# Two graph attention layers on eight cores: guard sums of the last part four tiles sooner, finish steps at other tiles, the last normalisation on VectorE

## The chip, the cores and the metric

The kernel runs as one program on the eight cores of one Trainium2 chip, with no exchange between them. The metric is the device time in microseconds (us) of the slowest core; each core's span runs from its first to its last instruction. TensorE is called PE in the profile, VectorE DVE, ScalarE ACT, GpSimd POOL, SyncE SP.

## What is computed

Two graph attention layers over 4096 nodes with 64 features share a 4096 x 4096 adjacency; each is followed by a residual and a layer normalisation:

```python
def layer(values, s, d, adj):                # s: one number per query, d: one per key
    e = leaky_relu(s[:, None] + d[None, :])  # slope 0.2
    e = where(adj > 0, e, -9e15)
    return softmax(e, axis=1) @ values

x1 = layernorm(x + elu(layer(entities, x @ W0 @ a1, entities @ W0 @ a2, adj) + x))
x2 = layernorm(x1 + elu(layer(x1 @ W1.T, x1 @ W1.T @ a1, x1 @ W1.T @ a2, adj)))
```

The output is x2. Each core returns 512 of its rows.

## The kernel before, in words

Every core computes the first layer for all 4096 queries, in eight groups of 512 (groups 0 to 7 in the order of the program; `G` is 8), and the second layer for its own 512 queries, which are group 5 of the first layer. A group is 32 tiles of 128 keys (`T`). The second layer is the last part, n = 8; its 32 tiles are split at tile 24 (`SPLIT`) in two halves, `FIRST` and `LAST`, each with its own guard and its own accumulator. One tile is a step with five pieces on three engines, linked by semaphores:

- DVE, `score_step` (L863): a bank of PSUM becomes a masked score, 128 keys x 512 queries. There are five banks, so DVE can be five tiles ahead of ACT.
- PE, `fill` (L1228): adds the row u, the height of each query, to that bank. fill(k) waits for score(k).
- ACT, `exp_step` (L556): the exponential, into one of 20 buffers.
- PE, `use` (L1246): multiplies the probabilities with the values into an accumulator, four tiles at a time (`use_quad`).
- PE, `count` (L1259): sums the probabilities for the denominators, four tiles at a time.

The row u comes from a guard, an upper estimate of each query's largest score. `guard_sums` (PE, L1201) multiplies the adjacency with weights that ACT makes from the keys (`make_weights1`, L547); ACT copies the sums (`keep_sums`, L610); PE turns them (`turn_sums`, L1219); DVE makes heights of them in a chain of ten small instructions (`guard`, L791 to L846), which ends with `u_wide` (L840); PE spreads this over the partitions (`spread_u`, L1325) and ACT copies it (`keep_u`, L582). The first fill of a group or of a half waits for that copy. `guard` is a generator: `next(guards)` makes one piece of the chain, so the loop over tiles says how many pieces stand behind which score.

The results of a group are finished two groups later, beside other tiles. POOL does `attend` (L410 to L425: divide, residual, elu, with ACT's exponential `exp_neg`, L614, in the middle), then, two groups after the group itself, `normalise` (L432 to L438), `make_keys` and `add_keys`; in between DVE makes the row sums (`sum_rows`, L1070), each of which waits for POOL's product and is waited for by POOL's next step. POOL also issues the loads of the adjacency (`load`, L358), one group's 4 MB between `attend` and `normalise`. For the own group POOL makes one product more, for the own queries in the second layer, and DVE one row sum more, three offsets and a diagonal (`own_queries_row`).

Everything is ordered by hand. Each engine's program is a loop over tiles with comparisons such as `if jt == EXP_NEG_AT`; the constants at the head of `two_attention_layers` are the tile numbers. PE's loop goes by eight tiles in groups 0 to 7 and by four in the last part: fills, products, fills, counts, with other work between them (`beside`, and in the last part the comparisons in the loop itself). A line number is that of the kernel before; from ACT's part on the changed kernel has the same lines one or two lower.

After the last tile the two halves are joined (`join_parts`), and `finish` normalises: DVE makes rows and means, ACT the squares (`square_last`, L627), DVE the variance (`spread_var`, L948), POOL its power -1/2 (`take_power`, L501), DVE the result, one of four tiles at a time (L1060).

## Time and profile before

| | us |
|---|---|
| time, three runs | 363.47, 362.57, 363.38 (median 363.38) |
| time of the profiled execution | 363.97 |
| its span, slowest core (core 0) | 361.7 |
| spans of the eight cores | 356.0 to 361.7 |
| busy on core 0: PE, DVE, ACT, POOL | 310.1, 281.1, 212.4, 170.4 |
| share of the span: PE, DVE, ACT, POOL | 86%, 78%, 59%, 47% |

The profile is of core 0. Times in a timeline are us from the start of its span; a row gives the start, the length, engine, line and operation, what it writes and reads, how many instructions it stands for, and in brackets the idle time of that engine before it and who ended it. In a row of a stretch, the engines' busy times stand with the number of instructions, then the granted clock of TensorE as a share of 2.4 GHz (1.00 or, at 1.2 GHz, 0.50; a number between is a mean over the stretch), the DMA engines' busy share and GB/s. Matmuls overlap in PE's pipeline, so the length of a row can reach over the start of the next. In the table of this core the groups start about every 31.8 us from group 2 on, and the last part's scores start at about 303 us.

### The profile page before, as it was taken

The page shows a single profiled execution, that of the slowest core. Times are in us where ns is not written, and L with a number is a line of the kernel's source. Part 1 is how long each engine was busy: PE and PEld are TensorE (multiplying, and loading weights), DVE is VectorE, ACT ScalarE, POOL GpSimd, SP SyncE. Part 2 cuts the span into 40 slices and gives each one's busy share as a digit, 9 for nine tenths or more (in the row PEclk, how much of TensorE's full clock was granted, in tenths as well). Part 3 has the DMA queues.
Part 4 walks back from the last instruction along what each step waited for, and adds up shares of the span by engine and source line. Part 5 has one row for each costly group of instructions (what it writes and reads, how often), then busy time and mean ns, then how long its engine had stood idle before and what let it go on. Part 6 is the DMA issues. An engine that isn't in the chain of part 4 may idle for free.

```text
span 361.7 us, 5590 instructions; the slowest of 8 cores (356.0 to 361.7 us)
## 1 busy us (share of the span) xinstructions
PE 310.1 (86%) x1938; PEld 90.7 (25%) x1938; DVE 281.1 (78%) x541; ACT 212.4 (59%) x377; POOL 170.4 (47%) x250
## 2 busy tenths in 40 slices
PE   3341498799999999999999999999999899987990
PEld 2100122122222322322232232223222222322340
DVE  2690298288879699789879978997999889787624
ACT  0020255369568676776867667676778655575542
POOL 8860000020347456847675584846556575732001
PEclk9999999899999999999999999999999999999896
DMA  7999999999999993998599399800000000000000
GB/s 156 176 178 181 202 175 174 169 171 181 172 166 176 162 168 70 158 165 148 84 156 162 80 169 155 144 1 2 0 3 0 0 3 0 2 0 0 3 0 15
DMA packets 5995, 37.28 MB, mean 103 GB/s; under 512 B 720, under 2 KB 1104, under 8 KB 1744
## 3 DMA queue, kind: packets, MB, share of 16 engines
q0 software_dynamic: 4608, 33.56, 56.4%
q1 hardware_dynamic: 1360, 3.38, 3.6%
q8 instruction: 15, 0.25, 0.3%
q14 instruction: 12, 0.10, 0.1%
HBM read 70.35 MB, written 0.13 MB: 195 GB/s over the span
## 4 chain that ended last, share of the span: by engine, by line
PE 52%; DVE 18%; issue 12%; DMA 9%; POOL 4%; ACT 2%; another core or an unknown queue 1%; POOLq 0%; DVEq 0%; ACTq 0%
PE acc L1246 24%; PE sums L1259 12%; DVE score L863 12%; DMA edges<-in_adj_dram 9%; PE score L1228 7%; PE sums L1201 3%; PE acc L1219 2%; PE acc L1201 1%; ACT probs L556 1%; DVE u_whole L832 1%; PE acc L1280 1%; DVE heights L821 1%; DVE heights L825 1%; DVE u_wide L840 1%
## 5 line engine op out<-in xcount | busy, mean ns | idle before, releaser
L863 DVE SCALAR_TENSOR_TENSOR score<-s_row,nd_col,edges 128x512 f32<-128x512 f32 x288 | 222.7, 820 | 31.2 <-ACT probs L556 29.7
L556 ACT ACTIVATE probs<-score,d_col 128x512 f32<-128x512 f32 x288 | 182.2, 688 | 87.9 <-PE score L1228 87.7
L1246 PE MATMUL acc<-probs,values 128*64 128x512 f32 x576 | 143.4, 617 | 0.0
L1259 PE MATMUL sums<-probs,den_ones 128*9 128x512 f32 x576 | 70.7, 603 | 0.0
L1228 PE MATMUL score<-u_rows,ones_b 32*128 32x512 bf16 x288 | 52.3, 395 | 10.6 <-DVE score L863 9.8
L1246 PEld LDWEIGHTS acc<-probs,values 128*64 128x64 f32 x576 | 35.6, 138 | 60.0 <-issue 50.1
L358 POOL DMA_DIRECT2D edges<-in_adj_dram x32 | 17.9, 569 | 63.0 <-DVE score L863 62.2
L1228 PEld LDWEIGHTS score<-u_rows,ones_b 32*128 32x128 bf16 x288 | 13.2, 91 | 89.0 <-DVE score L863 59.0
L410 POOL TENSOR_TENSOR tmp_a<-value_sum,dens 128x256 f32<-128x256 f32 x7 | 5.1, 729 | 46.3 <-issue 30.1
L1201 PE MATMUL sums<-edges,guard_weights 128*8 128x512 bf16 x192 | 13.4, 419 | 13.5 <-DMA edges<-in_adj_dram 11.4
L1259 PEld LDWEIGHTS sums<-probs,den_ones 128*9 128x9 f32 x576 | 12.0, 91 | 30.1 <-issue 30.1
L501 POOL TENSOR_TENSOR last_stats<-last_stats,half_neg 128x4 f32<-128x4 f32 x2 | 2.6, 1280 | 33.9 <-DVE last_stats L948 33.9
L610 ACT COPY sums_sb<-sums 128x512 f32<-128x512 f32 x11 | 6.6, 601 | 18.3 <-PE sums L1201 15.4
L791 DVE TENSOR_REDUCE found<-acc 128x32 f32<-128x128 f32 x10 | 2.9, 287 | 17.9 <-PE acc L1219 17.9
L1310 PE MATMUL acc<-nodes_T_sb,query_weights 64*128 64x512 f32 x16 | 9.9, 701 | 6.7 <-DMA nodes_T_sb<-in_nodes_T_dram 6.7
L573 ACT ACT_TABLE_LOAD x1 | 1.3, 1283 | 19.2 <-DVE shift L765 19.2
L582 ACT CAST u_rows<-acc 128x512 bf16<-128x512 f32 x10 | 5.8, 583 | 11.1 <-PE acc L1325 11.1
L437 POOL TENSOR_TENSOR stats<-stats,half_neg 128x4 f32<-128x4 f32 x7 | 10.0, 1430 | 0.6
L1201 PE MATMUL acc<-edges,guard_weights 128*8 128x512 bf16 x96 | 6.2, 385 | 3.7 <-DMA edges<-in_adj_dram 3.7
L1201 PEld LDWEIGHTS sums<-edges,guard_weights 128*8 128x8 bf16 x192 | 4.0, 86 | 21.3 <-DMA edges<-in_adj_dram 13.9
L1219 PE MATMUL acc<-ident,sums_sb 128*128 128x128 f32 x48 | 8.3, 299 | 1.0 <-ACT sums_sb L610 1.0
L424 POOL TENSOR_SCALAR tmp_a<-tmp_a 128x256 f32<-128x256 f32 x7 | 4.2, 603 | 9.1 <-ACT tmp_a L614 9.0
(200 smaller groups left out, 288.0 us busy)
## 6 DMA issues: line engine op xcount, KB each, us to landing
edges<-in_adj_dram POOLq DMA_DIRECT2D x32, 1024.0 KB, 26.3
values<-in_entities_dram SPq DMA_DIRECT2D x1, 1024.0 KB, 8.1
nodes_T_sb<-in_nodes_T_dram SPq DMA_DIRECT2D x8, 128.0 KB, 10.1
x<-in_nodes_dram SPq DMA_DIRECT2D x1, 896.0 KB, 14.6
x<-in_nodes_dram SPq DMA_DIRECT2D x1, 128.0 KB, 18.5
out_dram<-values SPq DMA_DIRECT2D x1, 128.0 KB, 1.7
w_sb<-n_weights_of_layers_dram SPq DMA_DIRECT2D x1, 98.0 KB, 2.1
```

Of the source, the lines that this page charges most:

```text
L358: pool.dma_start(edges[:, g % SLOTS, c * CT:(c + 1) * CT, :], adj[g, c]).then_inc(chunk_in[g % SLOTS][c], 16)
L437: mine(pool.tensor_tensor(stats[:, 1, :], stats[:, 3, :], half_neg[:, :], ALU.pow))
L556: nc.scalar.activation(probs[:, k % PROBS, :], score[k % BANKS][:, :], ACT.Exp, bias=d_col[:, layer_of(n), jt:jt + 1], scale=BIG).then_inc ...
L582: nc.scalar.copy(u_rows[:, m % 2, :], row_bank(m)[:, :]).then_inc(rows_kept, 1)
L610: nc.scalar.copy(sums_sb[:, :, :], by_tile(rows[:, :])).then_inc(sums_kept, 1)
L863: dve.scalar_tensor_tensor(out=score[k % BANKS][:, :], in0=s_row[:, n % 2, :], scalar=nd8_col[:, layer_of(n), jt:jt + 1], in1=edges[:, edg ...
L1201: last = pe.matmul(guard_bank(m)[q * QUAD:q * QUAD + WINDOWS, :], guard_weights[:, min(part, 1), jt, :], edges[:, edge_slot(n), jt, :], st ...
L1219: last = pe.transpose(by_tile(sums_out(c)[:, :])[:, t, :], sums_sb[:, t, :], ident[:, :])
L1228: pe.matmul(score[k % BANKS][:, :], ones_b[r:r + QUAD, :], u_rows[r:r + QUAD, m % 2, :], start=False, stop=True, skip_group_check=True).th ...
L1246: ins = pe.matmul(acc[m % 2][h:h + HALF, :], values[layer_of(n)][:, jt, :], probs[:, k % PROBS, :], start=k < first_step(m) + 2, stop=k >= ...
L1259: last = pe.matmul(sums[q * QUAD:q * QUAD + WINDOWS + 1, :], den_ones[:, :], probs[:, (b * QUADS + q) % PROBS, :], start=b * QUADS == firs ...
L1310: pe.matmul(row_bank(n)[:, :], query_weights[h:h + HALF, :], nodes_T_sb[h:h + HALF, :], start=True, stop=True).then_inc(rows_spread, 1)
```

## The change

It has three parts. In the last part, the guard sums of the half LAST stand in PE's block of tile 12 instead of 16, ACT's copy of them and PE's turn at tile 16 instead of 20; DVE starts the chain after score 19 instead of 21, with three pieces a tile instead of five; and PE spreads u at the end of the block of tile 20, ahead of the count, instead of at the start of the block of tile 24, where the products now stand between the two pairs of fills as in every other block. In the groups, the row sums, ACT's weights and ACT's exponential stand at other tiles, with one set of numbers for the early groups and one for the last. In the end of the program, DVE centres the rows, squares and sums them, in place of ACT's squares with the mean as bias, and multiplies all four tiles in one instruction.

```diff
-    OWN_ROWS_AT, OWN_AT = 15, 16
-    EXP_NEG_AT = 25
-    WEIGHTS_AT = 15
+    OWN_ROWS_AT, OWN_AT = 17, 19
+    EXP_NEG_AT, LATER_EXP_NEG_AT = 28, 25
+    WEIGHTS_AT, LATER_WEIGHTS_AT = 16, 14
...
-    ATTENDED_ROWS_AT, ROWS_AT = T - 1, (5, 10)
+    ROWS_AT = (2, 7, 12)
+    LATER_ROWS_AT = (T - 1, 4, 9)
...
-    LAST_ROWS_AT, LAST_AT = (3, 7), 9
+    LAST_ROWS_AT, LAST_AT = (T - 1, 3, 7), 9
...
-    LAST_SUMS_AT, LAST_KEEP_SUMS_AT, LAST_TURN_AT, LAST_GUARD_AT = 16, 20, 20, 21
+    LAST_SUMS_AT, LAST_KEEP_SUMS_AT, LAST_TURN_AT, LAST_GUARD_AT = 12, 16, 16, 19
...
-                if n >= 2 and jt == (WEIGHTS_AT if n < G else LAST_WEIGHTS_AT - 1):
+                if n >= 2 and jt == (WEIGHTS_AT if n < G - 1 else LATER_WEIGHTS_AT if n < G else LAST_WEIGHTS_AT - 1):
                     make_weights1(n - 2)
-                if 0 < n < G and jt == EXP_NEG_AT:
+                if 0 < n < G and jt == (EXP_NEG_AT if n < G - 2 else LATER_EXP_NEG_AT):
                     exp_neg(n - 1)
...
             exp_last(LAST)
-            square_last(G, values[0][:, OWN, :])
...
             def finish():
 
-                to = values[0][:, OWN, :]
+
+                to, room = values[0][:, OWN, :], last_room(LAST)[0]
                 for _ in add_elu(G, LAST, values[1][:, OWN, :], to):
                     pass
-                spread_var(G)
-                dve.wait_ge(mean_made, 2)
+                dve.wait_ge(dve_step, steps[0])
+                mine(dve.tensor_tensor(to, to, wide(last_stats[:, 1, :]), ALU.add))
+                mine(dve.tensor_tensor(room, to, to, ALU.mult))
+                mine(dve.tensor_reduce(last_stats[:, 5, :], room, AX.X, ALU.add))
+                dve.tensor_scalar(last_stats[:, 3, :], last_stats[:, 5, :], 1.0 / F, EPS, ALU.mult,
+                                  ALU.add).then_inc(spread_var_made, 1)
                 dve.wait_ge(scale_made, 2)
-                for t in range(GT):
-                    last = dve.tensor_scalar(to[:, t, :], to[:, t, :], last_stats[:, 1, t:t + 1],
-                                             last_stats[:, 4, t:t + 1], ALU.add, ALU.mult)
-                last.then_inc(normed, 1)
+                dve.tensor_tensor(to, to, wide(last_stats[:, 4, :]), ALU.mult).then_inc(normed, 1)
...
-                rows_at = ROWS_AT if n < G else LAST_ROWS_AT
-                if n >= 2 and jt in rows_at:
-                    sum_rows(n - 2, 1 + rows_at.index(jt))
-                if 0 < n < G and jt == ATTENDED_ROWS_AT:
+                rows_at = ROWS_AT if n < G - 1 else LATER_ROWS_AT if n < G else LAST_ROWS_AT
+                if n >= 2 and jt in rows_at[0 if n < G - 1 else 1:]:
+                    sum_rows(n - 2, rows_at.index(jt))
+                if n in (G - 2, G - 1) and jt == T - 1:
                     sum_rows(n - 1, 0)
...
                 if n == G and LAST_GUARD_AT <= jt < SPLIT - 1:
-                    for _ in range(5):
+                    for _ in range(3):
                         next(guards, None)
...
             for k in range(G * T, STEPS, QUADS):
                 jt = k % T
-                if jt == SPLIT:
-                    spread_u(LAST)
-                    use_quad(k - QUADS)
                 fills(k, (0, 1))
...
-                if jt != SPLIT:
-                    use_quad(k - QUADS)
+                use_quad(k - QUADS)
                 fills(k, (2, 3))
+                if jt == SPLIT - QUADS:
+                    spread_u(LAST)
```

PE in the last part, blocks of tiles 16 and 20, before (L1228 fills, L1246 products, L1259 counts, L1201 the guard sums, L1219 their turn):

```order
L1259 MATMUL sums<-probs,den_ones 9x512 x4
L1201 MATMUL acc<-edges,guard_weights 8x512 [waits weights_made,chunk_in2_3,neg_made,den_read]
L1201 MATMUL acc<-edges,guard_weights 8x512 x3
L1201 MATMUL acc<-edges,guard_weights 8x512 [waits weights_made]
L1201 MATMUL acc<-edges,guard_weights 8x512 x3
L1228 MATMUL score<-u_rows,ones_b 128x512 [waits scored] x2
L1219 MATMUL acc<-ident,sums_sb 128x128 [waits den_read,sums_kept]
L1219 MATMUL acc<-ident,sums_sb 128x128 x3
L1246 MATMUL acc<-probs,values 64x512 [waits exped] x4
```

and the same place now, which is the end of the block of tile 12 and the block of tile 16:

```order
L1261 MATMUL sums<-probs,den_ones 9x512 x4
L1203 MATMUL acc<-edges,guard_weights 8x512 [waits weights_made,chunk_in2_3,neg_made,den_read]
L1203 MATMUL acc<-edges,guard_weights 8x512 x3
L1203 MATMUL acc<-edges,guard_weights 8x512 [waits weights_made]
L1203 MATMUL acc<-edges,guard_weights 8x512 x3
L1230 MATMUL score<-u_rows,ones_b 128x512 [waits scored] x2
L1221 MATMUL acc<-ident,sums_sb 128x128 [waits den_read,sums_kept]
L1221 MATMUL acc<-ident,sums_sb 128x128 x3
L1248 MATMUL acc<-probs,values 64x512 [waits exped] x4
```

The guard sums stand four tiles sooner; behind them come the fills of tiles 16 and 17 and the turn, where the fills of tiles 20 and 21 and the turn stood.

PE at the split, before (L1325 the spread of u, L1283 the turn of the first half's accumulator):

```order
L1228 MATMUL score<-u_rows,ones_b 128x512 [waits scored] x2
L1259 MATMUL sums<-probs,den_ones 9x512 x4
L1325 MATMUL acc<-ident_b,u_wide 128x128 [waits rows_kept,u_wide_made]
L1325 MATMUL acc<-ident_b,u_wide 128x128 x3
L1246 MATMUL acc<-probs,values 64x512 [waits exped] x4
L1228 MATMUL score<-u_rows,ones_b 128x512 [waits scored,rows_kept]
L1228 MATMUL score<-u_rows,ones_b 128x512 [waits scored] x3
L1259 MATMUL sums<-probs,den_ones 9x512 x4
L1228 MATMUL score<-u_rows,ones_b 128x512 [waits scored] x2
L1283 MATMUL acc<-w_sb,acc_sb 128x64 [waits acc_kept]
```

and now:

```order
L1230 MATMUL score<-u_rows,ones_b 128x512 [waits scored] x2
L1327 MATMUL acc<-ident_b,u_wide 128x128 [waits rows_kept,u_wide_made]
L1327 MATMUL acc<-ident_b,u_wide 128x128 x3
L1261 MATMUL sums<-probs,den_ones 9x512 x4
L1230 MATMUL score<-u_rows,ones_b 128x512 [waits scored,rows_kept]
L1230 MATMUL score<-u_rows,ones_b 128x512 [waits scored]
L1248 MATMUL acc<-probs,values 64x512 [waits exped] x4
L1230 MATMUL score<-u_rows,ones_b 128x512 [waits scored] x2
L1261 MATMUL sums<-probs,den_ones 9x512 x4
L1230 MATMUL score<-u_rows,ones_b 128x512 [waits scored] x2
L1285 MATMUL acc<-w_sb,acc_sb 128x64 [waits acc_kept]
```

The spread has moved from behind the count of tiles 16 to 19 to ahead of it, and the products of tiles 20 to 23 from ahead of the fills of tiles 24 to 27 to between them.

DVE in group 7, tiles 11 to 17, before (the TENSOR_REDUCE into s_col is the row sum for the own queries, L741 to L1080 are the offsets and the diagonal):

```order
L863 SCALAR_TENSOR_TENSOR score<-s_row,nd_col,edges 128x512 [waits exped] x5
L1070 TENSOR_REDUCE s_col<-tmp_b 128x4 [waits rows_ready]
L863 SCALAR_TENSOR_TENSOR score<-s_row,nd_col,edges 128x512 [waits exped,chunk_in1_2]
L741 TENSOR_SCALAR s_over<-s_col,span 128x4 [waits rows_summed]
L742 TENSOR_SCALAR s_rest<-s_col,shift 128x4
L1076 TENSOR_SCALAR s_col<-s_col,shift 128x4
L863 SCALAR_TENSOR_TENSOR score<-s_row,nd_col,edges 128x512 [waits exped]
L872 TENSOR_REDUCE raw_dens<-acc 128x4 [waits sums_turned]
L1080 TENSOR_TENSOR diag<-ident,s_col 128x512 [waits dve_step]
L863 SCALAR_TENSOR_TENSOR score<-s_row,nd_col,edges 128x512 [waits exped]
```

and now, tiles 10 to 18:

```order
L863 SCALAR_TENSOR_TENSOR score<-s_row,nd_col,edges 128x512 [waits exped] x6
L863 SCALAR_TENSOR_TENSOR score<-s_row,nd_col,edges 128x512 [waits exped,chunk_in1_2]
L863 SCALAR_TENSOR_TENSOR score<-s_row,nd_col,edges 128x512 [waits exped]
L1072 TENSOR_REDUCE s_col<-tmp_b 128x4 [waits rows_ready]
L872 TENSOR_REDUCE raw_dens<-acc 128x4 [waits sums_turned]
L863 SCALAR_TENSOR_TENSOR score<-s_row,nd_col,edges 128x512 [waits exped]
L882 TENSOR_SCALAR dens<-raw_dens 128x4 [waits normed,den_read]
L863 SCALAR_TENSOR_TENSOR score<-s_row,nd_col,edges 128x512 [waits exped]
L886 SCALAR_TENSOR_TENSOR dens<-dens,raw_dens 128x4 [waits dve_step]
```

The row sum that waits for POOL stands two scores later, and the offsets and the diagonal follow three tiles later still, behind the denominators' first steps (L872 to L886).

## Rows read from the trace of the kernel before

**Rows 1.** Busy time by stretch, core 0 (engines, granted clock, DMA share, GB/s)
```profile
203.70:235.50 31.80, 31.05 (x209) 8.70 (x206) 28.44 (x49) 22.56 (x40) 21.04 (x27) 1.00 0.82 133
299.20:331.00 31.80, 29.61 (x177) 9.10 (x177) 25.98 (x52) 20.90 (x43) 17.18 (x23) 1.00 0.00 1
331.00:350.00 19.00, 17.33 (x96) 5.78 (x98) 10.43 (x33) 8.56 (x17) 0.00 (x0) 0.91 0.01 1
336.00:340.00 4.00, 4.00 (x21) 1.21 (x17) 1.85 (x3) 0.58 (x1) 0.00 (x0) 0.61 0.02 4
```

**Rows 2.** Timeline, core 0, tiles 20 to 29 of group 4
```profile
194.44 0.68 DVE L821 SCALAR_TENSOR_TENSOR heights<-heights,span,s_over 128x4 f32<-128x4 f32 x1
200.99 0.38 PE L1228 MATMUL score<-u_rows,ones_b 32*128 32x512 bf16 x1 [0.75 <-DVE score L863]
201.93 1.04 POOL L425 TENSOR_TENSOR values<-values,tmp_a 128x256 f32<-128x256 f32 x1
```

**Rows 3.** Timeline, core 0, tiles 14 to 18 of group 7
```profile
283.15 0.73 POOL L473 TENSOR_TENSOR tmp_b<-values,w_all 128x256 f32<-128x256 f32 x1
283.92 0.42 DVE L1070 TENSOR_REDUCE s_col<-tmp_b 128x4 f32<-128x256 f32 x1 [1.66 <-POOL tmp_b L473]
285.98 0.86 PE L1228 MATMUL score<-u_rows,ones_b 32*128 32x512 bf16 x2
287.84 0.39 PE L1228 MATMUL score<-u_rows,ones_b 32*128 32x512 bf16 x1 [1.00 <-DVE score L863]
```

**Rows 4.** Timeline of PE, core 0, tiles 12 to 20 of the last part
```profile
323.92 1.05 PE L1259 MATMUL sums<-probs,den_ones 128*9 128x512 f32 x8
325.62 0.39 PE L1228 MATMUL score<-u_rows,ones_b 32*128 32x512 bf16 x1 [0.34 <-DVE score L863]
325.94 1.94 PE L1246 MATMUL acc<-probs,values 128*64 128x512 f32 x8
328.99 0.61 PE L1201 MATMUL acc<-edges,guard_weights 128*8 128x512 bf16 x8
330.28 0.66 PE L1219 MATMUL acc<-ident,sums_sb 128*128 128x128 f32 x4 [0.36 <-ACT sums_sb L610]
```

**Rows 5.** Timeline, core 0, tiles 14 to 28 of the last part, all engines
```profile
323.79 5.12 DVE L863 SCALAR_TENSOR_TENSOR score<-s_row,nd_col,edges 128x512 f32<-128x512 f32 x6
323.89 0.23 ACT L547 ACTIVATE guard_weights<-z_new 128x32 bf16<-128x32 f32 x1 [1.21 <-DVE z_new L987]
330.98 0.29 DVE L791 TENSOR_REDUCE found<-acc 128x32 f32<-128x128 f32 x1 [2.08 <-PE acc L1219]
332.12 0.21 DVE L821 SCALAR_TENSOR_TENSOR heights<-heights,span,s_over 128x4 f32<-128x4 f32 x1
333.44 0.23 DVE L840 TENSOR_TENSOR u_wide<-u_whole,u_wide 128x16 bf16<-128x16 f32 x1
334.59 0.38 PE L1228 MATMUL score<-u_rows,ones_b 32*128 32x512 bf16 x1 [1.15 <-DVE score L863]
335.99 0.61 PE L1325 MATMUL acc<-ident_b,u_wide 128*128 128x128 bf16 x4
336.53 3.21 PE L1246 MATMUL acc<-probs,values 128*64 128x512 f32 x8
341.94 1.10 PE L1283 MATMUL acc<-w_sb,acc_sb 128*128 128x64 f32 x8
```

**Rows 6.** Timeline, core 0, the end of the program
```profile
352.62 0.42 DVE L1047 TENSOR_TENSOR tmp_a<-tmp_a,last_dens 128x256 f32<-128x256 f32 x1
...
354.96 0.42 DVE L937 TENSOR_REDUCE last_stats<-values 128x4 f32<-128x256 f32 x1
355.49 0.16 DVE L941 TENSOR_SCALAR last_stats<-last_stats 128x4 f32<-128x4 f32 x1
357.15 0.17 DVE L948 TENSOR_SCALAR last_stats<-last_stats 128x4 f32<-128x4 f32 x1 [1.50 <-ACT attended L627]
358.53 0.98 DVE L1060 TENSOR_SCALAR values<-values,last_stats 128x64 f32<-128x64 f32 x4 [1.20 <-POOL last_stats L501]
```

14 lines of the change are left out of this document (7 added, 7 removed).

## The prediction

> **What bounds the kernel now.** I read the busy times by stretch first, then the timelines of the places that the change touches. In a steady group [rows 1] TensorE (PE) is busy 31.05 of 31.80 us, so a tile costs about 31.80 / 32 = 1.0 us of PE, and work that leaves DVE, ACT or POOL there is worth nothing unless PE waits for it. The last part is different: its first 31.80 us have 29.61 busy, the next 19.00 only 17.33, at a granted clock of 0.91 on average; in the 4 us from 336 the mean is 0.61, a mix of the level 2.4 GHz and the level 1.2 GHz. So the time that can be had lies in waits of PE: one per steady group, one in group 7, a cluster in the last part; and in the end of the program, where PE has nothing left to do.
>
> **The change part by part.** The sum is made against the profiled execution: span 361.7 us of core 0, 363.97 with what lies around it, which is 0.59 above the median 363.38 of the three runs shown. I carry the differences over to the median.
>
> *Finish steps per group, groups 2 to 6.* In groups 2 to 6 the row sums that DVE makes for POOL, of the group two before, stand after tile 2 (so far after tile 31 of the group before), 7 and 12 (so far 5 and 10); ACT's exponential of the negative parts stands ahead of tile 28 instead of 25 up to group 5. PE's wait in a steady group is the 0.75 at 200.99 [rows 2], released by a DVE score of tile 26. In front of that score DVE has the denominators (from tile 17) and the guard chain (from tile 17), and both are slowed where POOL's attend steps overlap: the guard step L821 takes 0.68 there [rows 2] and 0.21 where POOL is idle [rows 5]. None of that moves: denominators and guards keep their tiles, and attend still starts when the denominator is there. So I take no gain. What moves is POOL's tail: L425, now 201.93 to 202.97 [rows 2], comes three tiles later with the exponential, at about 206, beside scores 0 to 2 of the next group; the DMA issues and the row sums of that group follow it. What covers this is DVE's lead at the start of a group: it ends its last scores before PE asks for them, and loses the row sum after tile 31. If the cover is gone, PE waits at a fill of tiles 2 to 5. Bounds: no gain, since what ends PE's wait is not moved; a loss of at most one held instruction, 0.68 - 0.21 = 0.47 a group, in the five groups 2 to 6: 2.4 us. I take 0, since DVE and POOL both have time left in this stretch (28.44 and 21.04 of 31.80 [rows 1]). The loads that are issued after L425 fetch a block that PE needs a whole group later; DMA is busy at 0.82 in the group shown, so three us of delay are hidden there.
>
> *Group 7.* DVE stands 1.66 us at its row sum for the own queries, for POOL's product that ends at 283.88, and what is queued behind it on DVE is score 16 and all after it. PE pays for it: its fill of tile 18 comes at 287.84, after 1.00 of idle time, and the two fills before it span 0.86, where one takes 0.39 [rows 3]. The change puts this sum after tile 17 and the sums that POOL's chain waits for one tile sooner (4 and 9), so the product is there about one score's time sooner, near 283.2, and DVE comes to the sum two scores after 282.26, where it now falls idle (283.92 - 1.66), near 283.8: no wait. The three offsets and the diagonal go to tiles 19 and 20; PE asks for tile 21 behind 1.9 us of products and the guard sums, so they have cover. Gain between 1.00 and 1.00 + 0.47; I take 1.2.
>
> *Guard sums of the last part.* Now: the sums start at 328.99, ACT copies them, PE turns them at 330.28 after 0.36 of waiting [rows 4], and DVE, which stood 2.08 us for that, starts its chain at 330.98 and has u_wide at 333.67 [rows 5]. Score 23 waits behind the chain, PE waits 1.15 for it, then spreads u at 335.99 and must wait again, for ACT's copy of it, with no products left that don't depend on it but those of tiles 20 to 23; they take 3.21 at the low clock where four tiles take 1.94 at the full one [rows 4, 5]. The path that sets the end passes the turn of the first half's accumulator (341.94).
>
> After: sums behind the count of tile 12's block, copy at tile 16, turn in tile 16's block, DVE's chain in three pieces after scores 19, 20 and 21, spread at the end of tile 20's block, and its copy under the count of four tiles. The path from the count at 323.92: count 1.05; guard sums 0.61; three blocks of four tiles (16, 20, 24) at 3.37 each, the time from the fill at 325.62 to the guard sums at 328.99, = 10.1; turn 0.66; spread 0.61; two fills 0.39: 13.4 us, to 337.3. To this I add three waits of the size of those that PE shows in such places, 0.34 and 0.36 [rows 4]: for ACT's copy of the sums, for score 21, for ACT's copy of u. That makes 338.4, and 341.94 - 338.4 = 3.5 us gained, 1.3 of it (3.21 - 1.94) the clock. DVE meets it: scores 16 to 21 take 5.12 / 6 = 0.85 each from 323.79, so score 19 ends at 327.2, when the turn (324.97 + 0.61, fills 0.39, the wait 0.36 and 0.66: 327.0) is done; the chain took 2.7 us with one score inside (330.98 to 333.67), with two it is 3.5, u_wide at 330.7, two us before PE comes to the spread. One new risk: the sums' last tiles need the weights that ACT makes from 323.89 to 324.12, and PE now comes at about 325.0. That is 0.9 of margin, where it was 4.9. Bounds of the gain: 4.6 without the three waits, 2.2 if the clock falls here as before.
>
> *Last normalisation.* ACT's four squares and DVE's sum go (355.65, where L941 ends, to 357.32, where L948 ends: 1.67 us). In their place DVE adds the mean, squares, sums and scales: 0.42 + 0.42 (as the TENSOR_TENSOR of the same shape), 0.42 (as the TENSOR_REDUCE), 0.17 (as L948), and about 0.1 between them: 1.53. POOL's power stays. Then one product of 128x256, 0.42, replaces four instructions that take 0.98 [rows 6]. Gain 0.14 + 0.56 = 0.7, all of it on the path, as nothing runs beside it.
>
> The Trainium skill speaks against this last piece: VectorE: DVE Perf Modes, "The perf-mode tier table", lets fp32 TENSOR_SCALAR in SBUF run at two elements a cycle and TENSOR_TENSOR at one. With the fixed cost in its section on the TRN2 errata, an estimate by that page is 4 x (58 + 32) / 0.96 = 375 ns for the four and (58 + 256) / 0.96 = 327 ns for the one, 0.05 gained in place of 0.56. The rows show 0.98 and 0.42, and the rows decide; by the page the whole change would give 0.5 less.
>
> Sum: 1.2 + 3.5 + 0.7 = 5.4 us. From the profiled 363.97 that is 358.6, from the median 363.38 it is 358.0.
>
> **The rivals.**
>
> *B, the clock.* The same waits go, but the slowest core still spends some 3 us of the last part at 1.2 GHz, since some waits remain (those that I add). For: the eight cores span 356.0 to 361.7 with mean clocks that differ, so the fall comes at different places on them. Against: the large waits (1.15, and that behind the spread) are gone. 1.3 us come back: 359.3.
>
> *C, the group starts.* POOL's tail beside scores 0 to 2 costs each of the five groups 0.47: 363.4 - 5.4 + 2.4 = 360.4.
>
> *D, the change doesn't do what it says.* PE comes to the guard sums before the weights do, because the chain DVE - POOL power - DVE - ACT behind them runs late, and stands there until its old time. The last part then keeps its time; group 7 and the end remain: 363.4 - 1.9 = 361.5. For: the margin falls to 0.9 us. Against: both ends of it hang on the same scores.
>
> *E, slower.* POOL's two-input steps and DVE's scores exclude each other wholly, not by 0.47: then every group's start loses all of L425 (1.04) and the row sum behind it (0.42), 1.46 a group and 7.3 in five, and the time is 363.4 - 5.4 + 7.3 = 365.3. It decides from some 1.1 us a group, 5.4 / 5. Against it: beside POOL L821 lost 0.47, not 1. That an instruction fully blocks until the other ends is the rule of the Trainium skill, SBUF — State Buffer, "Who interferes with whom", for DVE with two SBUF inputs against GpSimd; row L821 bears out a hold, not the whole length of POOL's step.
>
> **How the numbers follow.** Forecast 0.55, B 0.20, C 0.12, D 0.05, E 0.04, and 0.04 that gains and costs cancel. A change under 0.3% (1.1 us) is about what a measurement of this kernel can't tell from none. Forecast, B, C and D are all faster by more than that (361.5 is 0.5%): 0.92; within it 0.04; slower 0.04. The range goes from 356.5 (no waits in the last part, 1.05, and 1.47 in group 7: 356.7, and a little for the core that is slowest) to 360.9, above C; D, E and the tails are left out.
>
> **What would show it.** Right: no wait of DVE for POOL at tile 15 to 17 of group 7 and PE's fill of tile 18 right behind that of 17; DVE's 2.08 before the guard chain gone; PE's turn of the first half's accumulator about 13 to 15 us behind the count of tile 12's block (now 18.0), at the full clock; 3.1 us from L941's end to the last product's end (now 3.86). Groups 3 to 6 still 31.8 us long, with the wait of 0.75 in place. Wrong: a group that is longer, a PE wait at a fill of tiles 2 to 5, an idle PE in front of the moved guard sums, or a low clock in the last part.

## The result, and the profile after

The changed kernel takes 357.47 us (median of 4 runs, 357.04 to 359.40), the kernel before on the same chip 363.31 (4 runs, 362.57 to 363.47): the ratio is 0.9846, with a 95% interval of 0.9820 to 0.9871. The forecast was 358.0.

The profiled execution after (359.40, slowest core 6, span 357.3) has a span 4.4 us shorter than the one before, and that is less than the work gained. Until the first fill of group 2 the kernel loads and prepares, and the cores differ: 108.8 to 112.3 us before, 109.7 to 114.1 after. The two slowest cores come from this phase's upper end, 112.26 and 114.12, so I count from that fill to the end of the span. Before, that is 249.4 on core 0 and 247.2 to 249.6 on the others; after, 243.1 to 243.2 on all eight. The 247.2 are cores 4 and 7, where no clock falls in the last part and group 7 takes 34.10; against them the gain is 4.0. Against core 0 the difference is 6.25, by milestones (the first fills of the groups, PE's count in tile 12's block, PE's turn of the first half's accumulator):

| us | before, core 0 | after, core 6 | difference |
|---|---|---|---|
| group 2 | 32.02 | 32.10 | +0.08 |
| groups 3, 4, 5 | 31.83 each | 31.42 to 31.44 | -1.19 together |
| group 6 | 31.97 | 32.20 | +0.23 |
| group 7 | 34.74 | 33.29 | -1.45 |
| last part, first fill to the count | 17.46 | 17.47 | +0.01 |
| the count to the turn | 18.02 | 14.58 | -3.44 |
| the turn to the end | 19.73 | 19.24 | -0.49 |

*The stretches.* Busy time by stretch after, core 6 (columns as in [rows 1]): group 5 from its first fill to the next group's, and the two stretches that lie to the last part's first fill (306.00, before 306.47) as the second and third of [rows 1] do.

```profile
209.08:240.51 31.43, 31.01 (x208) 8.62 (x206) 28.57 (x49) 22.47 (x39) 21.16 (x26) 1.00 0.82 135
298.73:330.53 31.80, 30.16 (x177) 9.26 (x177) 27.84 (x63) 20.65 (x43) 16.85 (x23) 1.00 0.00 1
330.53:349.53 19.00, 17.89 (x114) 7.11 (x110) 10.20 (x30) 9.73 (x18) 0.00 (x0) 1.00 0.00 1
```

In the steady group PE's idle time is 0.42 us (31.43 less 31.01; 0.75 in the stretch of [rows 1]), and the last part's 29.61 of 31.80 busy have become 30.16, its 17.33 of 19.00 at a clock of 0.91 17.89 at 1.00. No core's clock falls in the last part before PE's last product; in the final stretch behind it, it falls to 1.2 GHz as it did before.

*Group 7.* Timeline after, core 6: POOL's product, DVE's scores and sum behind it, PE's fills of tiles 16 to 18, and PE's next wait, at tile 26:

```profile
282.77 1.01 POOL L474 TENSOR_TENSOR tmp_b<-values,w_all 128x256 f32<-128x256 f32 x1
283.95 1.42 DVE L863 SCALAR_TENSOR_TENSOR score<-s_row,nd_col,edges 128x512 f32<-128x512 f32 x2 [0.76 <-ACT probs L557]
285.29 0.41 DVE L1072 TENSOR_REDUCE s_col<-tmp_b 128x4 f32<-128x256 f32 x1
287.09 0.39 PE L1230 MATMUL score<-u_rows,ones_b 32*128 32x512 bf16 x3
296.81 0.39 PE L1230 MATMUL score<-u_rows,ones_b 32*128 32x512 bf16 x1 [0.81 <-DVE score L863]
```

DVE's wait for POOL, 1.66 in [rows 3], is gone: POOL's product ends at 283.78, DVE comes to the sum two scores later, at 285.29; the 0.76 that it waits there are for ACT. PE's fills of tiles 16 to 18 follow one another, where that of tile 18 came 1.86 us behind that of tile 16 (287.84 and 285.98 in [rows 3]).

*The last part.* Timeline after, core 6, what answers to [rows 4, 5]:

```profile
323.14 0.39 PE L1230 MATMUL score<-u_rows,ones_b 32*128 32x512 bf16 x1 [0.75 <-DVE score L863]
323.46 1.05 PE L1261 MATMUL sums<-probs,den_ones 128*9 128x512 f32 x8
324.32 0.61 PE L1203 MATMUL acc<-edges,guard_weights 128*8 128x512 bf16 x8
324.87 0.68 PE L1230 MATMUL score<-u_rows,ones_b 32*128 32x512 bf16 x2
325.62 0.66 PE L1221 MATMUL acc<-ident,sums_sb 128*128 128x128 f32 x4
326.90 0.28 DVE L791 TENSOR_REDUCE found<-acc 128x32 f32<-128x128 f32 x1
329.37 0.85 PE L1230 MATMUL score<-u_rows,ones_b 32*128 32x512 bf16 x2
330.02 0.23 DVE L840 TENSOR_TENSOR u_wide<-u_whole,u_wide 128x16 bf16<-128x16 f32 x1
332.34 0.40 PE L1327 MATMUL acc<-ident_b,u_wide 128*128 128x128 bf16 x4
334.24 0.39 PE L1230 MATMUL score<-u_rows,ones_b 32*128 32x512 bf16 x2 [0.53 <-ACT u_rows L583]
334.56 1.94 PE L1248 MATMUL acc<-probs,values 128*64 128x512 f32 x8
338.04 1.10 PE L1285 MATMUL acc<-w_sb,acc_sb 128*128 128x64 f32 x8
```

PE does not wait for the weights: guard sums follow the count. The chain starts with no wait in front of DVE (2.08 before), u_wide is there 2.1 us ahead of the spread, and the products behind the spread take 1.94 where they took 3.21 [rows 5]. Three waits are left between the count and the turn. One stands in brackets, 0.53 for ACT's copy of u. Two hide in the length of a row: two fills take 0.39 where nothing holds the second, but 0.68 for tiles 16 and 17 and 0.85 for tiles 20 and 21, so 0.29 and 0.46 go to waiting for scores 17 and 21.

*The end.* Timeline after, core 6, from L941 to the last product:

```profile
351.59 0.16 DVE L941 TENSOR_SCALAR last_stats<-last_stats 128x4 f32<-128x4 f32 x1
351.71 0.42 DVE L1058 TENSOR_TENSOR values<-values,last_stats 128x256 f32<-128x256 f32 x1
353.33 1.02 POOL L502 TENSOR_TENSOR last_stats<-last_stats,half_neg 128x4 f32<-128x4 f32 x1 [25.78 <-DVE last_stats L1061]
354.38 0.42 DVE L1064 TENSOR_TENSOR values<-values,last_stats 128x256 f32<-128x256 f32 x1 [1.13 <-POOL last_stats L502]
```

From the end of L941 to the end of the last product are 3.05 us (3.86 before [rows 6]). That is 0.81 less, but only 0.49 reaches the end: from the last product to the end of the span are 2.5 us, where the kernel before has 2.2. The instructions at the end of the program, before (L71, span 361.68) and after (L72, span 357.29), with their length in ns and their start in us, show which engine is last:

```profile
L71 POOLq DRAIN  x1: 3757/3757/3757, 357.4 to 357.4; - x1
L71 SPq DRAIN  x1: 13/13/13, 361.5 to 361.5; - x1
```

```profile
L72 POOLq DRAIN  x1: 3757/3757/3757, 353.3 to 353.3; - x1
L72 SPq DRAIN  x1: 13/13/13, 356.8 to 356.8; - x1
```

SyncE's DRAIN stands behind the landing of the output's store, 0.21 us ahead of the end before and 0.51 after. POOL's takes 3.76 us in every kernel, from about the start of POOL's last step (the power, L501 or L502), and is over 0.55 us ahead of the end before, 0.23 after. So the store was last before, and POOL is last now.

*The steady group, where no gain was forecast.* Timelines of group 4 before (core 0: scores 21 and 22, and POOL's first attend step) and after (core 6: scores 21 to 23, POOL's step, and PE's fill of tile 26):

```profile
193.32 1.20 DVE L863 SCALAR_TENSOR_TENSOR score<-s_row,nd_col,edges 128x512 f32<-128x512 f32 x1
193.36 0.61 POOL L410 TENSOR_TENSOR tmp_a<-value_sum,dens 128x256 f32<-128x256 f32 x1 [4.63 <-issue]
195.04 1.30 DVE L863 SCALAR_TENSOR_TENSOR score<-s_row,nd_col,edges 128x512 f32<-128x512 f32 x1
```

```profile
195.10 0.75 DVE L863 SCALAR_TENSOR_TENSOR score<-s_row,nd_col,edges 128x512 f32<-128x512 f32 x1
195.24 1.07 POOL L411 TENSOR_TENSOR tmp_a<-value_sum,dens 128x256 f32<-128x256 f32 x1 [1.91 <-issue]
196.25 0.75 DVE L863 SCALAR_TENSOR_TENSOR score<-s_row,nd_col,edges 128x512 f32<-128x512 f32 x1
197.52 1.31 DVE L863 SCALAR_TENSOR_TENSOR score<-s_row,nd_col,edges 128x512 f32<-128x512 f32 x1
202.23 0.39 PE L1230 MATMUL score<-u_rows,ones_b 32*128 32x512 bf16 x1 [0.42 <-DVE score L863]
```

Before, score 21 takes 1.20 and score 22 1.30, and PE's wait at tile 26 is the 0.75 of [rows 2]. After, both take 0.75 and only score 23 is long; the wait is 0.42. Counted from the group's first fill, the fill of tile 26 comes at 24.57 us (24.89 before), that of tile 29 at 27.09 (27.49), and the group ends at 31.43 (31.83). The experiments had to say why. The kernel before has the order of the second timeline too, in group 2 (core 0), where PE waits 0.41 at tile 26 and 0.17 at tile 29:

```profile
129.74 0.76 DVE L863 SCALAR_TENSOR_TENSOR score<-s_row,nd_col,edges 128x512 f32<-128x512 f32 x1
129.89 1.07 POOL L410 TENSOR_TENSOR tmp_a<-value_sum,dens 128x256 f32<-128x256 f32 x1 [7.20 <-issue]
```

*The group starts, where a loss was a rival.* PE's fills of tiles 3 to 5 of group 6, before (core 0) and after (core 6):

```profile
241.95 0.39 PE L1228 MATMUL score<-u_rows,ones_b 32*128 32x512 bf16 x3
```

```profile
242.71 0.69 PE L1230 MATMUL score<-u_rows,ones_b 32*128 32x512 bf16 x3
```

The third of them comes 0.29 later, without a wait in brackets: DVE ends score 5 2.43 us after the group's first fill (1.94 before), and PE could have used it at 2.20. In group 2 the fill of tile 5 is 0.53 late, in group 7 0.12; in groups 3 to 5 score 5 ends at 2.08 (1.90 before), just in time.

### The profile page after: what moved, and what is told of

It is laid out like the page before. It is cut to its first block, busy times and chain, and to the rows that moved or that the text cites. A ratio compares the mean times of both kernels' runs of the same rounds, so it can differ in the third digit from the quotient of the medians.

```text
span 357.3 us, 5581 instructions; the slowest of 8 cores (352.8 to 357.3 us)
## 1 busy us (share of the span) xinstructions
PE 308.4 (86%) x1938; PEld 90.1 (25%) x1938; DVE 281.7 (79%) x541; ACT 210.2 (59%) x369; POOL 173.5 (49%) x250
## 4 chain that ended last, share of the span: by engine, by line
PE 50%; DVE 21%; DMA 12%; issue 11%; POOL 2%; ACT 2%; another core or an unknown queue 1%; POOLq 0%; DVEq 0%; ACTq 0%
PE acc L1248 24%; DVE score L863 14%; PE sums L1261 11%; DMA edges<-in_adj_dram 8%; PE score L1230 7%; DMA x<-in_nodes_dram 4%; PE sums L1203 3%; PE acc L1221 2%; PE acc L1203 1%; ACT probs L557 1%; PE acc L1282 1%; DVE u_wide L840 1%; DVE heights L825 1%; PE acc L1312 1%
## 5 line engine op out<-in xcount | busy, mean ns | idle before, releaser
L1248 PE MATMUL acc<-probs,values 128*64 128x512 f32 x576 | 141.7, 611 | 0.0
L411 POOL TENSOR_TENSOR tmp_a<-value_sum,dens 128x256 f32<-128x256 f32 x7 | 6.9, 981 | 29.7 <-DVE dens L891 16.1
L502 POOL TENSOR_TENSOR last_stats<-last_stats,half_neg 128x4 f32<-128x4 f32 x2 | 2.6, 1280 | 30.6 <-DVE last_stats L1061 25.8
L461 POOL TENSOR_SCALAR nd_col<-d_col,shift 128x4 f32<-128x4 f32 x7 | 4.1, 584 | 10.4 <-DVE d_col L1072 10.4
```

Source lines behind the costliest of these rows:

```text
L411: mine(pool.tensor_tensor(tmp_a[:, :, :], over(value_sum[:, 0, :], GT), wide(dens[:, 0, :]), ALU.mult))
L1248: ins = pe.matmul(acc[m % 2][h:h + HALF, :], values[layer_of(n)][:, jt, :], probs[:, k % PROBS, :], start=k < first_step(m) + 2, stop=k >= ...
```

## The experiments

For each kernel the length of the stretch is given from its profile, where all eight cores agree within 0.2 us if nothing else is said: group lengths, the count to the turn, the turn to the end, and group 2's first fill to the end (243.15 in the changed kernel).

**The parts alone.** The first three put one part into the kernel before; the fourth is the changed kernel with groups 2 to 6 as before. All four ran on one chip, the kernel before 16 times (median 365.04).

e1_tail: before, with the last normalisation's edits alone (the whole new `finish`, and no squares by ACT for it); part of its diff:

```diff
+                mine(dve.tensor_tensor(to, to, wide(last_stats[:, 1, :]), ALU.add))
+                mine(dve.tensor_tensor(room, to, to, ALU.mult))
...
+                dve.tensor_tensor(to, to, wide(last_stats[:, 4, :]), ALU.mult).then_inc(normed, 1)
```

> The kernel before with the last normalisation of the change alone. My theory: 3.86 us from the end of L941 to the end of the last product become about 3.16, as in the changed kernel; the time falls by 0.7, to about 362.7. Rival (tensor_scalar at twice the rate of tensor_tensor on fp32): the four instructions cost little more than the one, the stretch falls by about 0.2 and the time by as much.

364.30 us, ratio 0.9983 (0.9963 to 1.0003). The turn to the end takes 19.24, as in the changed kernel; groups 3 to 6 are as before, and the count to the turn takes 18.0 to 18.1 on seven cores and 16.44 on one. So the last normalisation is worth 0.49 of this stretch, less than a comparison of runs can tell.

e2_last: before, with the last part's edits alone (below without the spread and the products at the split).

```diff
-    LAST_SUMS_AT, LAST_KEEP_SUMS_AT, LAST_TURN_AT, LAST_GUARD_AT = 16, 20, 20, 21
+    LAST_SUMS_AT, LAST_KEEP_SUMS_AT, LAST_TURN_AT, LAST_GUARD_AT = 12, 16, 16, 19
...
-                    for _ in range(5):
+                    for _ in range(3):
```

> The kernel before with the guard sums four tiles sooner, the chain in three pieces a tile and the spread ahead of the count, alone. My theory: from PE's count of tiles 8 to 11 in the last part to its turn of the first half's accumulator 14 to 15 us instead of 18.0, no stretch at 1.2 GHz between them; the time falls by 2.2 to 3.5, to 360 to 361. Rival (the clock falls all the same, since the fall comes from something else than these waits): the low level is still there on the slowest core, the stretch is about 16 us and the time about 361.5.

362.22, ratio 0.9921 (0.9897 to 0.9945). The count to the turn takes 14.58 on every core, at the full clock on every core. Group 7 keeps its 34.7 to 34.8 (34.09 on core 2).

e3_own: before, with group 7's edits alone.

```diff
-    OWN_ROWS_AT, OWN_AT = 15, 16
+    OWN_ROWS_AT, OWN_AT = 17, 19
...
-                if n >= 2 and jt == (WEIGHTS_AT if n < G else LAST_WEIGHTS_AT - 1):
+                if n >= 2 and jt == (WEIGHTS_AT if n < G - 1 else 14 if n < G else LAST_WEIGHTS_AT - 1):
...
-                rows_at = ROWS_AT if n < G else LAST_ROWS_AT
+                rows_at = ROWS_AT if n < G - 1 else (4, 9) if n < G else LAST_ROWS_AT
```

> The kernel before with the moves in group 7 alone (row sums after tiles 4 and 9, weights at 14, the own row sum after 17, offsets from 19). My theory: DVE's wait of 1.66 for POOL is gone, PE's fill of tile 18 follows that of 17 at once, group 7 is 1.2 to 1.5 us shorter (34.74 from the fill of its first tile to that of the last part's first), the time falls by about as much, to 362.0. Rival: the wait only changes its place, to the row sums after tiles 4 and 9 or to the guard chain from tile 24 on, and the time stays within 0.5.

362.77, ratio 0.9940 (0.9922 to 0.9958). Group 7 takes 33.28 to 33.29: the 1.45 come from this part alone. Not expected: the count to the turn takes 16.44 on all eight cores, at the full clock, though the last part is untouched. Timeline of PE, core 0, the fill of tile 23 ahead of the spread and the products behind it:

```profile
334.44 0.39 PE L1228 MATMUL score<-u_rows,ones_b 32*128 32x512 bf16 x1 [1.15 <-DVE score L863]
336.06 1.94 PE L1246 MATMUL acc<-probs,values 128*64 128x512 f32 x8
```

The wait of 1.15 ahead of the spread is still there, and the four tiles behind it take 1.94, not the 3.21 of [rows 5]. In the kernel before, three of the eight cores (1, 4, 7) show the same 16.44, and the others 18.0 to 18.1. The 1.6 us between the two levels of the clock are thus won with either part alone, in the one profiled execution of each, and can be won once.

On one core of the kernel before, the fall does not even stand behind the wait of 1.15. Core 3, busy time by stretch:

```profile
324.80:328.00 3.20, 3.20 (x9) 0.77 (x8) 2.98 (x4) 0.78 (x2) 2.19 (x4) 0.50 0.00 0
```

There PE is at 1.2 GHz before its waits of 0.36 for the sums and 1.15 for score 23 (which ends at 335.13), and the count to the turn takes 18.09 all the same.

e4_groups_back: the changed kernel, with groups 2 to 6 as before (below without the comparisons that go with the constants).

```diff
-    EXP_NEG_AT, LATER_EXP_NEG_AT = 28, 25
-    WEIGHTS_AT, LATER_WEIGHTS_AT = 16, 14
+    EXP_NEG_AT, LATER_EXP_NEG_AT = 25, 25
+    WEIGHTS_AT, LATER_WEIGHTS_AT = 15, 14
-    ROWS_AT = (2, 7, 12)
+    ROWS_AT = (T - 1, 5, 10)
```

> The changed kernel with the moves in groups 1 to 6 undone, all else as changed. If these moves are what took the steady group from 31.83 to 31.43 us: the group is 31.83 again, PE's wait at the fill of tile 26 is 0.75 again in groups 3 to 6, and the time is 0.9 to 1.6 above that of the changed kernel. Rival (it comes from elsewhere, such as another phase of loads in that run): the group stays at 31.43 and the time is that of the changed kernel.

360.36, ratio 0.9866 (0.9843 to 0.9888). Groups 3 to 6 are back at 31.83, 31.83, 31.83 and 31.97, and group 2's first fill to the end is 244.05 (245.39 on core 2, whose PE waits 1.16 for loads in group 2): the moves in the groups are worth 0.9 of the stretch. In the times, the intervals of this kernel and the changed one overlap.

**Which move in the groups.** Two theories stood for the 0.9. Theory 1: the two later row sums set whether score 21 or POOL's first attend step comes first. Theory 2: the tile of the exponential matters, since it held up ACT's work at tile 25. One profiled execution each, since the question is which waits change; each is the changed kernel with one edit.

e5_exp25, the exponential at its old tile in every group:

```diff
-    EXP_NEG_AT, LATER_EXP_NEG_AT = 28, 25
+    EXP_NEG_AT, LATER_EXP_NEG_AT = 25, 25
```

> The changed kernel with ACT's exponential ahead of tile 25 again in all groups; the row sums stay after tiles 2, 7 and 12. Theory 1 (the later row sums make POOL's key steps later, and with that DVE's score of tile 21 gets its operands before POOL's first attend step starts, so it isn't held): PE's wait at tile 26 stays at 0.42 and the group at 31.4 us. Theory 2 (the exponential delayed ACT's work at tile 25): the wait is 0.75 and the group 31.8.

e9_rows_5_10, the two later sums at their old tiles, the exponential at 28:

```diff
-    ROWS_AT = (2, 7, 12)
+    ROWS_AT = (2, 5, 10)
```

> The changed kernel with the row sums of groups 2 to 6 after tiles 2, 5 and 10 instead of 2, 7 and 12; the exponential stays ahead of tile 28. Theory 1 (order of score 21 and POOL's first attend step, set by the later row sums): the group is 31.8 us or longer and the wait at tile 26 is 0.75. Theory 2 (the exponential): the group stays at 31.4 and the wait at 0.42.

With the exponential at 25, groups 3 to 5 take 31.78 (244.1 to the end), but not with the old wait. Timeline of group 5, core 4 of e5_exp25:

```profile
232.57 0.39 PE L1230 MATMUL score<-u_rows,ones_b 32*128 32x512 bf16 x1 [0.31 <-DVE score L863]
233.98 1.05 POOL L426 TENSOR_TENSOR values<-values,tmp_a 128x256 f32<-128x256 f32 x1
235.64 0.39 PE L1230 MATMUL score<-u_rows,ones_b 32*128 32x512 bf16 x1 [0.17 <-DVE score L863]
```

The wait at tile 26 is 0.31, and a new one of 0.17 stands at tile 29: POOL's L426, the tail behind the exponential, holds score 29 (1.22, in the changed kernel 0.75). By the fills it costs more than the 0.17: that of tile 29 comes 0.56 behind that of tile 28, in the changed kernel 0.01. So the length came out as theory 2 said and the wait as theory 1 did, and neither reason holds: the loss is at tile 29, behind POOL's tail. With the sums at 5 and 10, groups 3 to 5 take 31.2 to 31.3 and the stretch 242.5 to 242.7, 0.6 less than the changed kernel: the two later sums, which theory 1 needed, are not the cause and cost 0.2 a group. Score 21 takes 0.75 in groups 3 to 5 of both kernels. What they share against the kernel before is a DVE that comes later to the end of the denominators: L891 starts 17.02 to 17.29 us after the group's first fill, against 16.95. From this I formed theory 3, and tested it with useless work.

e10_dve_later: the kernel before, with DVE delayed ahead of score 20 in three groups.

```diff
+                if jt == 20 and n in (3, 4, 5):
+                    for i in {3: (0,), 4: (1, 2), 5: (3, 4, 5, 6)}[n]:
+                        dve.memset(spare[:, i, :], 0.0)
                 if k >= BANKS:
                     score_step(k)
```

> The kernel before, with useless work added: VectorE sets a small unused tile of 128x16 to zero once, twice and four times ahead of score 20, in groups 3, 4 and 5 (group 2 is left as it was). Theory 3, the turn at POOL's first attend step: before, score 21 starts only 0.03 us ahead of POOL's L410, because VectorE comes early and waits for the exponential of tile 16; POOL then gets in first, score 21 takes 1.20 and score 22 1.30. If VectorE comes 0.07 to 0.3 later it no longer waits, score 21 goes first (0.75), POOL's step takes the hold (1.07 in place of 0.61), and PE's wait of 0.75 at tile 26 falls to 0.3 to 0.45 in group 3, somewhat more in groups 4 and 5 by what they were delayed; a wait at tile 29 of about 0.2 stays, as the exponential of the negative parts is still ahead of tile 25, so that groups 3 to 5 take 31.75 to 32.0. Group 2 keeps its 0.75. Rival, no turn: work added on VectorE just comes on top, PE's wait at tile 26 grows from 0.75 by what is added, to 0.8 to 1.2, and the groups get longer by as much (31.9, 32.0, 32.2).

Timelines of core 4, group 3 (one small instruction), then group 4 (two), from score 21, and in group 4 from the added instructions, to PE's waits:

```profile
161.27 1.21 DVE L864 SCALAR_TENSOR_TENSOR score<-s_row,nd_col,edges 128x512 f32<-128x512 f32 x1
161.31 0.61 POOL L411 TENSOR_TENSOR tmp_a<-value_sum,dens 128x256 f32<-128x256 f32 x1 [4.65 <-issue]
163.00 1.30 DVE L864 SCALAR_TENSOR_TENSOR score<-s_row,nd_col,edges 128x512 f32<-128x512 f32 x1
168.94 0.39 PE L1232 MATMUL score<-u_rows,ones_b 32*128 32x512 bf16 x1 [0.75 <-DVE score L864]
...
192.21 0.07 DVE L1136 MEMSET spare<- 128x16 f32 x1
192.24 0.07 DVE L1136 MEMSET spare<- 128x16 f32 x1
193.11 0.76 DVE L864 SCALAR_TENSOR_TENSOR score<-s_row,nd_col,edges 128x512 f32<-128x512 f32 x1
193.18 1.16 POOL L411 TENSOR_TENSOR tmp_a<-value_sum,dens 128x256 f32<-128x256 f32 x1 [4.67 <-issue]
194.28 0.75 DVE L864 SCALAR_TENSOR_TENSOR score<-s_row,nd_col,edges 128x512 f32<-128x512 f32 x1
200.24 0.38 PE L1232 MATMUL score<-u_rows,ones_b 32*128 32x512 bf16 x1 [0.29 <-DVE score L864]
203.31 0.39 PE L1232 MATMUL score<-u_rows,ones_b 32*128 32x512 bf16 x1 [0.17 <-DVE score L864]
```

In group 3 score 21 starts 0.04 us ahead of POOL's step, and all is as before: 1.21, 1.30, a wait of 0.75. In group 4 POOL's step comes 0.03 later, 0.07 behind the score. Now the score goes first (0.76), POOL's step takes the time (1.16 for 0.61), score 22 takes 0.75, and PE's wait is 0.29. Group 5, with four, reads the same. The groups take 31.84, 31.77 and 31.77: added work made two groups 0.06 shorter. It is not more because the fill of tile 26 comes 0.54 sooner than before (24.35 us after the group's first), but that of tile 29 0.55 behind that of tile 28 (0.08 before), as in e5_exp25. The rival, a wait longer by what was added, falls; so does my expectation for one instruction, which shifts the end of the denominators by 0.01 us, and that of a 0.75 in group 2, which had the other order from the start.

All the profiles together show how sharp the turn is. Over eight cores of thirteen kernels, POOL's first attend step starts at most 0.04 us behind a score 192 times, and each time the score takes 1.19 to 1.21; it starts 0.06 to 0.15 behind 320 times, and each time the score takes 0.74 to 0.76. What a move at another tile does is shift this lead.

**Two other details.** e7_spread_back: the changed kernel with the spread, and the products with it, at their old place at the split. One execution.

```diff
+                if jt == SPLIT:
+                    spread_u(LAST)
+                    use_quad(k - QUADS)
                 fills(k, (0, 1))
...
-                if jt == SPLIT - QUADS:
-                    spread_u(LAST)
```

> The changed kernel with the spread of u and the products at their old place at the split; the guard sums stay four tiles sooner. If the earlier guard sums alone carry the gain of the last part: from the count of tiles 8 to 11 to the turn 14.6 us as in the changed kernel. If the spread ahead of the count carries part of it, as the copy of u then stands under the count: 15.2 to 15.8, PE waiting for ACT's copy in front of the fill of tile 24.

The count to the turn takes 14.33, not 14.58, less than either expectation: the sooner guard sums bring the whole gain of the last part, and the spread ahead of the count costs 0.25 of it.

e8_guard13: the changed kernel with the guard chain of groups 2 to 6 from tile 13.

```diff
-    GUARD_AT = (17, 24)
+    GUARD_AT = (13, 24)
```

> The changed kernel with the guard chain of groups 2 to 6 from tile 13 on instead of 17, so that most of it is done before POOL's attend steps. If DVE's load from tile 17 to 26 is what PE waits for at tile 26: the wait of 0.42 is gone, the group is 31.0 us in place of 31.4, and the time 1.5 to 2 below that of the changed kernel. If POOL's holds of the scores alone set it: the wait stays above 0.3 and the time within 0.3% of the changed kernel.

356.82, ratio 0.9828 (0.9796 to 0.9861); before on that chip 363.32. Groups 3 to 5 take 31.33, groups 2 and 6 31.74 and 31.82, but group 7 33.76, 0.47 more: 242.6 to the end. DVE now waits 0.98 for PE's turn of the guard sums in front of the chain, and PE's fill of tile 18 comes 0.31 later. No wait stands in brackets at tile 26 any more, but the group is 0.1 shorter and not 0.4, so neither expectation fits; the time cannot be told from that of the changed kernel.

**Two versions beyond the changed kernel.** Two kernels, on one chip with the kernel before (363.59, 9 runs). e11_rows_spread joins e9_rows_5_10 and e7_spread_back; e12_rows_spread_guard14 also starts the guard chain of groups 2 to 6 at tile 14:

```diff
-    ROWS_AT = (2, 7, 12)
+    ROWS_AT = (2, 5, 10)
...
-    GUARD_AT = (17, 24)
+    GUARD_AT = (14, 24)
```

> The changed kernel with the row sums of groups 2 to 6 after tiles 2, 5 and 10 (not 2, 7 and 12) and with the spread of the last part back behind the count, at the split. If the two gains seen alone (0.6 and 0.25) add: 242.3 from group 2's first fill to the end, where the changed kernel has 243.15, and a ratio to the kernel before 0.0023 below its, 0.982. If they take from each other: 242.5 to 242.9.

> As the one beside it, and the guard chain of groups 2 to 6 from tile 14 in place of 17, so that it is over before POOL's attend steps start. Theory 3 says: no guard step stands between the held scores, PE's wait at tile 26 (0.30 there) is gone, groups 3 to 5 take about 31.05 to 31.2, and group 2's first fill to the end 241.7 to 242.1. Rival: VectorE waits for the turn of the guard sums as it did with the chain from tile 13 (0.98 there), PE waits 0.3 at tile 18, and the groups stay at 31.2 to 31.35: 242.3 to 242.6.

e11_rows_spread: 357.19, ratio 0.9815 (0.9800 to 0.9829), 242.3 to 242.5: in the stretch the two gains add, though the interval of the ratio still touches that of the changed kernel. e12_rows_spread_guard14: 355.09, ratio 0.9765 (0.9740 to 0.9790), whose interval lies below that of the changed kernel (0.9820 to 0.9871). Its groups 3 to 5 take 30.6 to 31.0, and group 2's first fill to the end 239.4 to 240.4, below what either theory gave. Half of what it gains on e11_rows_spread is in group 6 (31.0, there 32.26), which neither theory had; group 7 takes 33.76 again, 0.47 more, all of it at the fill of tile 5. Core 0, POOL's first step and the chain's last instruction in group 4, then group 5 as one stretch:

```profile
192.72 1.18 POOL L411 TENSOR_TENSOR tmp_a<-value_sum,dens 128x256 f32<-128x256 f32 x1 [2.55 <-issue]
193.31 0.67 DVE L840 TENSOR_TENSOR u_wide<-u_whole,u_wide 128x16 bf16<-128x16 f32 x1
```

```profile
206.26:237.26 31.00, 31.00 (x208) 8.63 (x206) 27.83 (x50) 22.54 (x39) 21.90 (x26) 1.00 0.85 137
```

Only the chain's last instruction is left when POOL starts, and PE is busy in all of the group's 31.00 us. That does not make 31.00 the least: core 1 has groups of 30.6 that are busy throughout too, with the fill of tile 26 right behind those of tiles 24 and 25, where it comes 0.36 later on core 0. A short wait inside PE's pipeline counts as busy here. Why the cores differ was not taken apart.

## Why the prediction was right, and where it was not

**The guard sums of the last part: right in size and place.** The term was 3.5 us, of it 1.3 the clock; the milestone moved by 3.44. The count to the turn was forecast as 13.4 of work and 1.05 of waits, 14.5, and took 14.58: 13.3 of work and 1.28 of waits. Two of the three waits stand where I put them, 0.46 for score 21 and 0.53 for ACT's copy of u; the third is 0.29 for score 17, not for the copy of the sums. The clock's part was 1.6 (18.02 against 16.44 between cores of the same kernel) and the moved work's 1.9, where I had 1.3 and 2.2: that their sum fits so well is luck. What was wrong is the reason for the clock. I had put its fall down to the waits in front of it; in e3_own the wait of 1.15 stays and no core falls, and on core 3 of the kernel before the fall comes ahead of that wait. What decides it is open. In e3_own only group 7 is different, so something ahead of the last part has a hand in it. But group 7's length does not decide it: core 1 of the kernel before has 34.75 and no fall, one core of e1_tail 34.10 and a fall.

**Group 7: right in mechanism, short in size.** 1.45 measured for 1.2, near the upper bound of 1.00 + 0.47, and that by chance. The fill of tile 18 lost not 1.47 but 1.86 behind that of tile 16, and all of this is gained; 0.12 of it goes at the fill of tile 5, behind the sum moved to tile 4 (e3_own has it too), and 0.28 at tile 26, where PE's wait grew from 0.53 to 0.81. On cores 4 and 7 of the kernel before, where group 7 takes 34.10, the same change is worth 0.8.

**The last normalisation: right on DVE, wrong on the path.** I forecast 0.7; DVE and POOL together came out 0.81 shorter, and the single product takes 0.42 as its row said. The step that failed is "all of it on the path, as nothing runs beside it": POOL's DRAIN of 3.76 us runs beside the product. Once the product was short, this DRAIN was the last to end, and of the 0.81 only 0.49 was left: the power starts 0.17 sooner behind L941 (1.58 for 1.75 us), and POOL's DRAIN had 0.34 to spare behind the store. e1_tail shows the same 0.49. The prediction's estimate by the Trainium skill, VectorE: DVE Perf Modes, took the fixed cost of 58 cycles from its section on the TRN2 errata. That section also says that this cost is too low, and gives (N + 151) / 0.96 for an fp32 TENSOR_TENSOR: an estimate of 0.42 us for the one product, which the trace has too.

**Groups 2 to 6: the step that failed.** The sentence "None of that moves" took a step's place in the table for its time. The denominators keep their tiles, but in groups 3 to 5 DVE comes to their end 0.07 to 0.34 us later, and that turned the order of score 21 and POOL's first step. Which of the moves makes DVE later was not taken apart: the row sum after tile 2 and the weights at tile 16 are in all three kernels, and no run moves them alone. Before, score 21 stands ready for the exponential of tile 16 and starts 0.04 ahead of POOL; POOL gets in first, and DVE loses 0.45 at score 21 and 0.55 at score 22. After, POOL's step comes 0.14 behind the score, the score goes first, and only score 23 is held. Lateness alone is not it: in group 6 of e9_rows_5_10 DVE comes 0.29 later, POOL's step 0.04 behind score 21, and the score takes 1.20. e10_dve_later shows that this order alone takes PE's wait from 0.75 to 0.29; e5_exp25 that the group gets more than 0.06 shorter only if the exponential also moves, since otherwise POOL's tail holds score 29; e4_groups_back that all the moves together are worth 0.9, net of groups 2 and 6, which got longer (+0.31). I had both parts of this in view as costs (rival C, rival E), and as gains not at all. So of what I said would show it, "Groups 3 to 6 still 31.8 us long, with the wait of 0.75 in place" did not hold.

**The rivals.** B, the clock, did not come in the profile of any kernel with the last part's or group 7's edits. C came in part, with two of the signs that I had named for being wrong: groups 2 and 6 are longer, and PE's fill of tile 5 comes 0.53 and 0.29 late there. With the exponential back at 25 (e5_exp25) it is 0.00 and 0.14, so POOL's later tail is a cause, as C said. In groups 3 to 5 the cover held, with 0.12 us left of 0.30. Together with 0.12 in group 7 the starts cost 0.94; the gains at tiles 26 and 29 hid it. D did not come: the guard sums are not preceded by idle time. E did not come, but what it rests on did: by the Trainium skill, SBUF — State Buffer, "Who interferes with whom", the one that issues first keeps the shared ports. The trace agrees in that, of both pairs shown, the second ends about half a us after the first: score 21 before ends 0.55 after POOL's step (194.52 and 193.97), POOL's step in group 4 of e10_dve_later 0.47 after the score (194.34 and 193.87). It does not show which issued first, as the row of the score starts first in both pairs. Here it decided on the side of a gain.

**The sum.** 5.4 forecast, 5.84 between the medians, 6.25 in the stretch from group 2 on. It missed 0.88 in groups 2 to 6 and 0.25 in group 7, and had 0.21 too much at the end and 0.06 in the last part: 0.86 in all. That the medians come so near the forecast is in part luck: they show 0.4 less than that stretch. In the profiled pair the rest lies ahead of group 2, where the cores of one run differ by 3.5 us and more; for the medians no run shows where it is.

## What to carry to other kernels

Where two engines hold each other up, ask which of their instructions comes first, and by how much: at 0.04 us any edit that shifts one engine can turn the order, and a move at another tile then has a price at this one. Take the contended step off the other engine's stretch (here, the guard chain three tiles sooner) before tuning the order. Look for waits in the starts of PE's instructions too, since a row that is longer than its like hides one without brackets. At the end of a program, look at what every engine still has to end, not at the last result alone. Count a gain of the clock once: two edits that each prevent the same fall don't add, so time each part alone.

## What had not been expected of the hardware

Two memsets of 0.07 us each, with no use, made a group 0.06 us shorter; one did nothing, as POOL's step then came no later behind the score. The clock at 1.2 GHz cost 1.6 us on five of the eight cores of one execution and on none of another in which the same last part ran behind a shorter group 7. POOL's DRAIN at the end of the program takes 3.76 us in all thirteen kernels, starts with POOL's last step, and can outlast the store of the output. A first attend step of POOL that started up to 0.04 us behind a score always held it; one that started 0.06 us or more behind was always held itself.
